# Local attention: keys ahead of a tile turned and multiplied at 64 queries, and a new order on three engines

**Profiler page.** One profiled execution on the slowest core, in us unless ns is written; L12 is line 12 of the kernel. 1 busy time (PEld: TensorE's weight loads), 2 busy tenths in 40 slices (PEclk: granted clock), 3 DMA queues, 4 the chain that ended last, 5 costly groups with the idle time before them and its releaser, 6 DMA issues. The chain is left out here.

```text
span 3548.7 us, 90571 instructions
## 1 busy us (share of the span) xinstructions
PE 3191.3 (90%) x35624; PEld 2159.8 (61%) x35624; DVE 2718.2 (77%) x5772; ACT 2046.0 (58%) x4127; POOL 1193.7 (34%) x818
## 2 busy tenths in 40 slices
PE   5799999979996999999999999998498898799988
PEld 3356555558885665655665656565377774577763
DVE  4577877645556888888888888888577777677867
ACT  2265656643334666666666666665376665466754
POOL 0100000010000233333333333333487873588861
PEclk8799999979998999999999999999699999899999
DMA  3200010010001333333333333332000000000000
GB/s 109 100 20 27 19 28 19 10 44 0 0 0 53 77 82 79 78 81 80 83 77 81 81 82 80 76 81 65 31 2 2 2 1 31 1 1 1 0 7 24
DMA packets 332102, 152.27 MB, mean 43 GB/s; under 512 B 290611, under 2 KB 304571, under 8 KB 331036
## 3 DMA queue, kind: packets, MB, share of 16 engines
q1 hardware_dynamic: 331724, 147.01, 16.5%
HBM read 35.71 MB, written 10.53 MB: 13 GB/s over the span
## 5 line engine op out<-in xcount | busy, mean ns | idle before, releaser
L1116 ACT ACTIVATE a_probs<-ps,a_row_min 128x1024 f32<-128x1024 f32 x512 | 570.6, 1114 | 335.4 <-DVE a_row_min L1086 326.4
L1086 DVE CUSTOM_DVE_ANT_0 ps<-ps,a_later 128x1024 f32<-128x1024 f32 x512 | 623.9, 1219 | 152.8 <-PE ps L1005 152.5
L1092 DVE STREAM_TRANSPOSE a_probs<-a_probs 128x1024 f32<-128x1024 f32 x512 | 635.3, 1241 | 1.6 <-ACT a_probs L1116 1.6
L1005 PE MATMUL ps<-a_k_part,a_q_part 64*128 64x512 f32 x3072 | 490.9, 428 | 51.3 <-ACT a_probs L1116 47.3
L1038 PE MATMUL ps<-a_probs,a_v_all 32*64 32x256 f32 x16384 | 508.8, 381 | 16.4 <-issue 15.0
L1038 PEld LDWEIGHTS ps<-a_probs,a_v_all 32*64 32x64 f32 x16384 | 352.6, 131 | 154.0 <-issue 98.3
L803 ACT ACTIVATE a_probs_T<-ps 128x512 f32<-128x512 f32 x576 | 312.1, 595 | 230.8 <-PE ps L642 195.1
L1005 PEld LDWEIGHTS ps<-a_k_part,a_q_part 64*128 64x128 f32 x3072 | 255.2, 187 | 281.1 <-issue 141.0
L969 POOL TENSOR_TENSOR a_q_part<-a_whole,a_q_part 128x512 fp32r<-128x512 f32 x64 | 81.6, 1275 | 827.3 <-ACT a_whole L1126 827.3
L744 DVE TENSOR_REDUCE a_maxima<-ps 128x1 f32<-128x512 f32 (+3 forms) x512 | 247.0, 503 | 104.4 <-PE ps L614 103.6
L1832 ACT ACTIVATE t_probs<-ps,t_minus_max,t_inv_norm 128x192 f32<-128x192 f32 x512 | 255.0, 508 | 68.0 <-DVE t_minus_max L1920 63.4
(11 more groups left out here) (230 smaller groups left out, 6354.4 us busy)
## 6 DMA issues: line engine op xcount, KB each, us to landing
a_v_all<-a_v_own SPq DMA_DIRECT2D x1024, 64.0 KB, 2.1
a_q_part<-a_q_part SPq DMA_DIRECT2D x256, 128.0 KB, 2.6
qk_dram<-pj_part SPq DMA_DIRECT2D x16, 512.0 KB, 3.7
a_q_rows<-qk_dram SPq DMA_DIRECT2D x192, 32.0 KB
a_k_rows<-qk_dram SPq DMA_DIRECT2D x192, 32.0 KB
mirrored<-bias_dram SPq DMA_DIRECT2D x2, 2048.0 KB
a_w_raw<-in_w_out SPq DMA_DIRECT2D x128, 32.0 KB, 2.2
e_w<-in_w SPq DMA_DIRECT2D x3, 1024.0 KB
```

What stands on the lines that cost most here:

```text
L1005: mm = pe.matmul(score_bank(k, c), q_tile(J, of_q, c, w), k_parts[J % 2][of_k][rows, :], start=(m == 0), stop=(m == 2), tile_position=(64 ...
L1086: dve.tensor_tensor_reduce(out=two, in0=two, in1=later[:, at:at + SEQ], scale=1.0, scalar=3e38, op0=ALU.add, op1=ALU.min, accum_out=row_mi ...
L1092: dve.transpose(own, own).then_inc(turned, 1)
L1116: act.activation(probs[J % 2][:, w, :], two, ACT.Exp, bias=row_min[:, slot:slot + 1], scale=-1.0, accum_out=row_sum[:, J % 2, w:w + 1]).th ...
```

**Old kernel.**

| what | value |
|---|---|
| median of 3 runs | 3557.67 us (3549.39 to 3562.81) |
| the profiled execution's own time | 3550.39 us |
| its span in the trace | 3548.7 us |
| granted TensorE clock, mean | 0.961 |
| PE busy | 3191.3 us (90%) |
| DVE busy | 2718.2 us (77%) |
| ACT busy | 2046.0 us (58%) |
| POOL busy | 1193.7 us (34%) |

**Task.**

```python
def local_attention(q, k, v):          # after l2norm, scales and rotation
    ...
    bk, bv = (look_around(bk), look_around(bv))   # window before, own window
    sim = jnp.einsum('bhwid,bhwjd->bhwij', bq, bk)
    mask = (i < j) | (i > j + WINDOW) | (j == -1)
    sim = jnp.where(mask, -jnp.finfo(sim.dtype).max, sim)
    attn = jax.nn.softmax(sim, axis=-1)
    out = jnp.einsum('bhwij,bhwjd->bhwid', attn, bv)
...
x = x + o @ wo
```

**Patch.** For keys of the tile ahead, only the first 64 queries of a tile can see any, so their turn takes 64 rows of probabilities and their product 64 columns. The product for the own keys comes first, with all 128 columns. Probability copies shrink from 512 to 384 columns. On PE front_turn moves ahead of the second scores. ACT takes both q and k out of PSUM (DVE took q), and copies the second half's probabilities ahead of the first half's exponentials. POOL computes the remainder of a rounded tile after scale and add_products.

```diff
+        QUERIES = P + LWIN
-        probs_T = [sb(f"probs_T{n}", [P, 2, BANK]) for n in range(2)]
+        probs_T = [sb(f"probs_T{n}", [P, 2, 2 * QUERIES]) for n in range(2)]
...  POOL, turn
-                    remainder(T + 3, b if ahead < TB else (b + 1) % BATCH, ahead % TB)
                     scale(2 * T, 0)
                     add_products(T + 2)
+                    remainder(T + 3, b if ahead < TB else (b + 1) % BATCH, ahead % TB)
                     scale(2 * T + 1, 1)
                     over_norm(T + 2, t + 2)
...  PE, turn_probs
-                        for own in range(2):
-                            col = j % 2 * 2 * P + own * P
-                            mm = pe.transpose(g.ps[:, 5 + j // 2, col:col + P], probs[s][:, j, own * P:(own + 1) * P], g.ident[:])
+                        col = j % 2 * QUERIES
+                        pe.transpose(g.ps[:, 5 + j // 2, col:col + P], probs[s][:, j, P:2 * P], g.ident[:])
+                        mm = pe.transpose(g.ps[:, 5 + j // 2, col + P:col + QUERIES], probs[s][TOP, j, 0:P], g.ident[TOP, TOP])
...  PE, product
-                        for own in range(2):
+                        for own, width in ((1, P), (0, LWIN)):
                             for odd in range(2):
                                 h = s * G + 2 * pair + odd
-                                col = odd * 2 * P + own * P
-                                mm = pe.matmul(g.ps[64 * odd:64 * odd + 64, 7, h // 2 * P:(h // 2 + 1) * P],
-                                               v_ring[:, t + own, h * LDH:(h + 1) * LDH], probs_T[s][:, pair, col:col + P],
-                                               start=(own == 0), stop=(own == 1), tile_position=(0, 64 * odd))
+                                col = odd * QUERIES + (1 - own) * P
+                                mm = pe.matmul(g.ps[64 * odd:64 * odd + 64, 7, h // 2 * P:h // 2 * P + width],
+                                               v_ring[:, t + own, h * LDH:(h + 1) * LDH], probs_T[s][:, pair, col:col + width],
+                                               start=(own == 1), stop=(own == 0), tile_position=(0, 64 * odd))
...  PE, turn
+                    front_turn(T + 1)
                     scores(b, t, 1)
-                    front_turn(T + 1)
...  ACT, evacuate; DVE's own evacuate of bank 5 likewise
-                    act.activation(probs_T[s][:, 1, :], g.ps[:, 6, :], ACT.Copy).then_inc(turned6, 1)
+                    act.activation(probs_T[s][:, 1, :], g.ps[:, 6, 0:2 * QUERIES], ACT.Copy).then_inc(turned6, 1)
...  ACT, take_qk
                     reach(act, front_done, n + 1)
+                    act.activation(flat(q_T[t % 2]), g.ps[:, 5, :], ACT.Copy).then_inc(q_out, 1)
...  ACT, turn
+                    if exists(b, t, 1):
+                        evacuate(2 * T - 1, 1)
                     exps(2 * T, t, 0)
                     if exists(b, t, 1):
-                        evacuate(2 * T - 1, 1)
                         take_out(2 * T - 2, 0)
...  DVE, turn (take_q and its first call go)
-                    take_q(T + 1, t + 1)
```

More of the change, by code:

```diff
@@ L1929, in evacuate @@
                     reach(dve, product_done, k - 1)
[L1930 to L1934, removed]
+                    dve.tensor_copy(probs_T[s][:, 0, :], g.ps[:, 5, 0:2 * QUERIES]).then_inc(turned5, 1)
                 def add(n, b, t):
@@ L1970, in _ @@
                 floor_norm(1)
-                take_q(0, 0)
                 batches(dve, turn)
```

**Estimate beforehand.** The prediction took a new loop through the normed keys to bound the kernel: 1.09 + 5.73 + 5.56 = 12.38 us a turn, likeliest 12.1 against 11.70; 0.4 x 64 = 25 us slower, so 3582 us, range 3555 to 3618.

**Outcome.** Run time went up by 2.6%.

The changed kernel took 3652.08 us (median of 4 runs, 3647.02 to 3656.61), against 3555.68 us before (3549.39 to 3562.81): ratio 1.026, 95% interval 1.0243 to 1.0278. It is slower by 96 us, where 25 were forecast.

What follows compares the result with a forecast made beforehand.

Steps and rivals of the forecast that it cites:

- loop through the normed keys: Turn of q and k 1.09, second scores to second scaling 5.73, on to normed keys 5.56: together 12.38 us, likeliest 12.1.
- smaller blocks are less work: On TensorE, four blocks of turns and products, each about 1.09 us, lose up to a quarter, some 1 us a turn.
- which loop sets the time, and that the turns lie off it: The loop through the normed keys sets the turn, 11.85 to 12.4 us; smaller products lie off it, only lengthening TensorE's wait.
- the wait of the shift: On VectorE, the second shift's 0.55 us, ending with GpSimd's scaling, can partly go; with the maxima's wait at most 0.5.

**Why the prediction was too low.**

**The measured outcome and its main cause.** The change made the kernel 2.6% slower, 3652 us against 3556. The main cause is the order of the blocks in the turn of the probabilities: a 128-row and a 64-row block alternate, and eight of them take 1.88 us where eight equal blocks took 1.06. With the same eight blocks sorted by size, and nothing else altered, the kernel took 3594.3 us: 58 us of the 96 are gone. With the new orders and the old sizes it took 3600.6.

**The loop through the normed keys: it closed, but it did not set the time.** The prediction said that a turn of q and k ahead of the second scores closes a loop over second exponentials, second scaling, power and normed keys, of 11.85 to 12.4 us, likeliest 12.1, against 11.7 for the time of one tile before. In the kernel with sorted blocks a tile took 12.14 us, and TensorE waited 1.16 us (median) for the normed keys. That wait does not come last, however. The second shift (VectorE's short instruction that multiplies the second half's row maxima by the inverse norms) takes 0.16 us by itself; it began 0.52 us before GpSimd's add was over and ended 0.02 us after it, so it was the add that let it go. Without that hold the predicted loop adds up to 11.77 us. The price of 35 us (3594.3 against 3559.2) is near the 25 that were forecast, but another loop brought it: the nearness is luck.

**The first failed step: smaller blocks are less work.** The prediction took up to a quarter off each turn and each product, some 1 us for each tile on TensorE, from rows of equal blocks. The products did fall, from 1.09 to 0.89 us. The turns rose from some 1.1 to 1.88, so that TensorE gained work: 2 x 0.8 for the turns less 2 x 0.2 for the products, about 1.2 us for each tile. With the new sizes alone, in the orders of before, the kernel took 3896 us: besides the slow turns the second shift then met the add and was held for some 2 us, and q, k and v ran at the lower granted clock. The Trainium skill states, in TensorEngine Tiling (Array Packing), Key Properties, that a change of the tiling mode drains TensorE. If going from 128 rows to 64 is such a change, which no run here shows, then by that rule blocks in alternation pay each time; the runs agree so far that 0.46 us a pair fell to 1.05 for all eight when there was one change in place of seven. The drain itself is in no row, so the reason for the cost stays open.

**The second failed step: which loop sets the time, and that the turns lie off it.** The prediction held that the sizes would only lengthen TensorE's wait for the normed keys. That wait was 0.30 us in the changed kernel, so little could be absorbed. The slow turn stood in another loop: second exponentials, second scaling, turn of the probabilities, their copy on ScalarE, first exponentials, first scaling, add of the rotated parts, second shift, and the second exponentials of the next tile. Its links add up to 13.01 us in the changed kernel, 12.31 with the new orders and the old sizes, and 12.14 with the blocks sorted, which is the time of a tile in each. Between the changed and the sorted kernel the link from the turn to its copy alone differs, 2.00 against 1.13 us. The prediction gave no term to two of the new orders that are links of this loop: ScalarE copies the second half's probabilities ahead of the first exponentials, and GpSimd's add follows the first scaling at once.

**The third failed step: the wait of the shift.** The prediction counted on the shift's wait of 0.55 to shrink. It grew to 1.41: the first scaling now starts 0.13 us ahead of the second scores, where it started 1.63 behind them before, so that it is over when the shift comes, and the shift meets the add that follows it. From the add's start to the second exponentials it is 2.40 us, where before it was 0.10. The shift reads two operands from SBUF; with the maxima kept in PSUM it took 0.16 us in all 128 cases. The Trainium skill, SBUF — State Buffer, Who interferes with whom, has it that a VectorE instruction with two SBUF inputs contends with a GpSimd instruction that reads SBUF; the trace agrees, with the shift's end 0.02 us behind that of the add. Yet freeing the shift alone took a tile at full clock only from 13.01 to 12.76 us, so the wait is one link and not the whole loss. That kernel took 3672.5 us: for about every second tile q, k and v ran at a lower granted clock, 3.70 us instead of 2.33.

**The sum.** From 11.60 to 12.14 us a tile by the loop through the probabilities with fast turns, and from there to 13.01 by the alternation: 0.54 x 64 = 35 us and 0.87 x 64 = 56 us. Together 91 of the 96 measured. The 56 are shown by the kernel with sorted blocks; that the 35 come from this loop is read from the traces, and no run opened it.

**What stays open.** With old sizes, new orders and q and k turned behind the second scores, the kernel took 3643.2 us: the loop through the normed keys was open, yet nothing was gained, as the add then waited 0.58 us for the turn of q and k and the shift, 0.06 us behind the add's start, was held for 2.32. That fits a loop that did not set the time, but the run moved the add too. Which of the new orders costs the 35 us stays open.

**What to carry to other kernels.**

Before cutting matmuls down, look at what stands next to them: here blocks of different row counts cost more in alternation than they saved, and sorting them by size took that cost away without other work. In a loop of engines with fixed orders, ask of each short VectorE instruction with two SBUF operands which GpSimd instruction will be under way when it comes; coming 0.06 us after the add's start, it was held for 2.3 us here. A predicted loop is a lower bound, so look for a second loop of nearly the same length before calling any term slack. And a wait on one engine does not show that its loop sets the time: here TensorE waited 1.16 us for the normed keys, while the loop through them was 0.37 us shorter than the one that ran through the probabilities. Ask at each link which of its waits ends last.

**What the runs showed of the hardware that was not expected.**

- Eight blocks turned in alternation of 128 and 64 rows took 1.88 us, sorted 1.05, eight of 128 rows 1.06.
- Not every GpSimd instruction holds the shift. The power, with two operands of 128x16 in SBUF, ran from 2905.22 to 2908.13 in the changed kernel, and the first shift began at 2906.33 inside it and took 0.16 us; so it was in all 59 tiles of that kernel whose first shift began inside the power. Under the add (changed kernel) and the scaling (kernel before) the second shift waited to their end, 0.02 us past it. The Trainium skill, SBUF — State Buffer, SBUF: two separate sides, has the pair locked for the whole instruction; for the add the trace agrees, for the power it does not, and the measurement decides. GpSimd's spans are rough in these profiles, but the shift began 1.1 us behind the power's start and was over 1.6 us ahead of its end.
- A wait on TensorE can be followed by slower work: with the sizes alone, a gap of 2.71 us was followed by stretches at 0.50 and 0.53 of full clock, in which q, k and v took 4.04 us instead of 2.33. With the maxima in PSUM a gap of 0.61 us was followed by 0.59 of full clock, and in the changed kernel one of 0.59 us was not; why stays open.
